# A top-2 mixture of experts in one loop over triples of 384 tokens, in a two-layer network on one core

**Trace summary.** How to read it: one execution, slowest core, us unless ns; L and a number is a source line. 1 busy time by engine, 2 the same in 40 slices (tenths; PEclk the granted TensorE clock), 3 DMA queues, 4 the chain that set the end, 5 groups by cost and what they waited for, 6 DMA issues and landing times. The chain is left out here.

```text
span 1254.5 us, 15894 instructions
## 1 busy us (share of the span) xinstructions
PE 1053.5 (84%) x5373; PEld 755.6 (60%) x5373; DVE 578.5 (46%) x1472; ACT 269.2 (21%) x582; POOL 171.6 (14%) x155
## 2 busy tenths in 40 slices
PE   1799999999999505999999999717899989899828
PEld 0355558744444205989988989613577866666526
DVE  4887760135443502554535545365441034845554
ACT  0232230111000103432332333102201122312230
POOL 0000103000000073340412415142000000000000
PEclk9799999999999757999999999958999997989959
DMA  8500012000000355163145145254001000000012
GB/s 273 214 1 1 1 61 93 2 1 0 1 0 1 142 140 185 52 235 124 55 162 185 49 169 187 69 152 150 1 2 34 1 1 1 1 1 2 1 43 82
DMA packets 41311, 90.11 MB, mean 72 GB/s; under 512 B 10379, under 2 KB 11460, under 8 KB 41246
## 3 DMA queue, kind: packets, MB, share of 16 engines
q1 hardware_dynamic: 23970, 49.64, 11.3%
q0 software_dynamic: 15968, 37.05, 9.1%
q10 hardware_dynamic: 1308, 2.56, 0.8%
HBM read 65.79 MB, written 23.41 MB: 71 GB/s over the span
## 5 line engine op out<-in xcount | busy, mean ns | idle before, releaser
L1036 PEld LDWEIGHTS bank<-slot_c,w_sb 128*128 128x128 f32 x1536 | 177.3, 194 | 3.0 <-DVE slot_c L1075 1.2
L1036 PE MATMUL bank<-slot_c,w_sb 128*128 128x128 f32 x1536 | 177.6, 277 | 0.8 <-DVE slot_c L1075 0.8
L1066 ACT ACTIVATE hid<-bank,b_sb 128x128 f32<-128x128 f32 x192 | 70.5, 367 | 203.1 <-PE bank L1036 202.9
L980 POOL TENSOR_TENSOR w_lo<-w_sb,w_hi 128x512 fp32r<-128x512 f32 x64 | 79.9, 1280 | 217.5 <-ACT w_hi L1054 217.5
L1085 DVE CAST hid_hi<-hid 128x128 fp32r<-128x128 f32 x192 | 62.3, 325 | 54.6 <-ACT hid L1066 54.6
L1045 PE MATMUL bank<-w_hi,hid_hi 128*128 128x512 f32 x192 | 77.2, 402 | 0.0
L1045 PE MATMUL bank<-w_lo,hid_hi 128*128 128x512 f32 x192 | 75.1, 391 | 0.0
L1045 PE MATMUL bank<-w_hi,hid_lo 128*128 128x512 f32 x192 | 74.8, 389 | 0.0
L242 PE MATMUL bank<-w_kv,xn_c 128*125 128x512 f32 x160 | 73.0, 599 | 0.0
L1323 PE MATMUL bank<-xn_c,qi 128*128 128x250 f32 x320 | 69.4, 380 | 2.8 <-PEq L1228 2.8
L1323 PEld LDWEIGHTS bank<-xn_c,qi 128*128 128x128 f32 x320 | 61.6, 193 | 10.7 <-issue 3.2
(11 more groups left out here) (302 smaller groups left out, 1791.3 us busy)
## 6 DMA issues: line engine op xcount, KB each, us to landing
w_sb<-in_L_ffn_w POOLq DMA_DIRECT2D x12, 2048.0 KB, 11.1
w_sb<-in_L_ffn_w SPq DMA_DIRECT2D x4, 2048.0 KB, 10.4
slots_x<-zeros SPq DMA_DIRECT2D x14, 512.0 KB, 5.6
slot_r<-slots_x SPq DMA_DIRECT2D x25, 256.0 KB, 2.8
slots_y<-y_sb SPq DMA_DIRECT2D x24, 256.0 KB, 2.0
out_x<-x_res SPq DMA_DIRECT2D x10, 250.0 KB
x_res<-in_x ACTq DMA_DIRECT2D x2, 1120.0 KB
w_kv<-in_L_mix_w_qkv SPq DMA_DIRECT2D x1, 2048.0 KB, 8.3
```

What stands on the lines that cost most here:

```text
L980: nc.gpsimd.tensor_tensor(w2_lo[:, e % 2, f], w2_sb[:, e % 2, f], w2_hi[:, e % 2, f].bitcast(F32), ALU.subtract).then_inc(s_wlo, 1)
L1036: ins = nc.tensor.matmul(hid_p[:, f % 4], w1_sb[:, q, b, f * P:(f + 1) * P], slot_c[:, b], start=b == 0, stop=b == KB - 1)
L1066: nc.scalar.activation(hid[:, f], hid_p[:, f % 4], ACT.Gelu, bias=b1_sb[:, q, f:f + 1]).then_inc(s_gelu, 1)
```

**Old kernel.**

| what | value |
|---|---|
| median of 3 runs | 1261.58 us (1259.54 to 1265.62) |
| profiled execution, its own time | 1256.42 us |
| its span | 1254.5 us |
| TensorE matmul busy | 1053.5 us (84%) |
| VectorE busy | 578.5 us (46%) |
| ScalarE busy | 269.2 us (21%) |
| GpSimd busy | 171.6 us (14%) |
| mean granted TensorE clock | 0.919 of full speed |

**Reference program.**

```python
scores = jax.nn.softmax(xf @ gate_w + gate_b, axis=-1)
top_w, top_i = jax.lax.top_k(scores, 2)
top_w = top_w / top_w.sum(axis=-1, keepdims=True)
combine = jnp.zeros((T, 8), xf.dtype).at[jnp.arange(T)[:, None], top_i].add(top_w)
out = jnp.zeros_like(xf)
for e in range(8):
    h = jax.nn.gelu(xf @ w1[e] + b1[e], approximate=False)
    out = out + combine[:, e:e + 1] * (h @ w2[e] + b2[e])
...
x = x + layer0_graph(xn) + layer0_attention(xn)
x = x + experts(layernorm(x))                 # the code above
x = x + layer1_graph(layernorm(x)) + layer1_attention(layernorm(x))
x = x + picked_expert(layernorm(x))
```

**Modification.** The experts run in one loop over triples of three times 128 tokens, all of one expert; an expert with more than 384 tokens has two or more. The expert's number is read from a table at each turn, and its weights are loaded for each triple into single buffers. Both layers are three fp32r products; the first has 384 columns, the second goes by parts of 128 tokens. VectorE and 20 small products build the inverse table, which says for each place of a triple which token stands there; three indirect DMAs gather a triple's rows from the stored rows, and three scatter its results to the tokens' own rows, first and second choice apart. The next layer loads those rows with plain DMAs. The filling with zeros goes away. The core of the diff:

```diff
-SLOTS = (2 * N - E0) // SLOT + E0 + 1
-SLOTS_SURE = 2 * N // SLOT + 1
+PARTS = 3
+TRI = PARTS * SLOT
+TRIPLES = (2 * N - 1) // TRI + E0
+SUBS = PARTS * (TRIPLES + 1)
...
+        rows_d = nc.dram_tensor("rows_d", (N, D), F32, kind="Internal").ap()
+        rows_y = nc.dram_tensor("rows_y", (2 * N + TRI, D), F32, kind="Internal").ap()
+        s_rows = sem("rows_stored")
...
-                        sp.dma_start(fill[:, c * width:(c + 1) * width], zeros[:]).then_inc(s_zfill, 16)
-                        sp.dma_start(spare[:, c * width:(c + 1) * width], zeros[:]).then_inc(s_zfill, 16)
...
+                    for c in range(2):
+                        sp.wait_ge(s_normed, NT + (c + 1) * HALF)
+                        tiles = slice(c * HALF, (c + 1) * HALF)
+                        for rows in (slice(0, EVEN), slice(EVEN, TP)):
+                            sp.dma_start(rows_d.rearrange("(t p) d -> p t d", p=TP)[rows, tiles], rows1[rows, tiles]).then_inc(s_rows, 16)
...
+            slot_r = place("slot_r", [P, PARTS, D], 20 * K)
...
+            w1_lo = place("w1_lo", [P, KB, F0], 40 * K, F32R)
+            w1_in = place("w1_in", [P, KB, F0], 40 * K)
...
+            w2_lo = place("w2_lo", [P, FB, D], 72 * K, F32R)
+            w2_in = place("w2_in", [P, FB, D], 72 * K)
...
+            hid_p = bank[:, 0:2, 0:TRI]
+            y_p = bank[:, 2:4, :]
+            turn_p = bank[:, 4:8, 0:TRI]
...
+            BY_POOL, BY_DVE = (0, 1, 2, 4, 5, 6), (3, 7)
...
+            def load_w1(sp, source):
+                for j in range(4):
+                    h, k = j // 2, 2 * (j % 2)
+                    sp.dma_start(w1_in[:, k:k + 2, h * D:(h + 1) * D], source[:, k:k + 2, h * D:(h + 1) * D]).then_inc(s_w1in[h], 16)
+            def w1_piece(tensor, h, b):
+                return tensor[:, b, h * D:(h + 1) * D]
+            def w1_high(act, n):
+                for h, b in W1_ORDER:
+                    if b == 0:
+                        act.wait_ge(s_w1in[h], 32 * n)
+                    nc.scalar.copy(w1_piece(w1_hi, h, b), w1_piece(w1_in, h, b)).then_inc(s_w1hi, 1)
+            def w1_low(eng, engine, h, b, done, n):
+                eng.wait_ge(s_w1hi, 8 * n - 8 + 4 * h + b + 1)
+                engine.tensor_tensor(w1_piece(w1_lo, h, b), w1_piece(w1_in, h, b), w1_piece(w1_hi, h, b).bitcast(F32),
+                                     ALU.subtract).then_inc(done, 1)
+            def gather(pool, part):
+                pool.indirect_dma_start(out=slot_r[:, part], out_offset=None, in_=rows_d,
+                                        in_offset=bass.IndirectOffsetOnAxis(ap=gather_now[:, part:part + 1], axis=0)
+                                        ).then_inc(s_xl, 16)
...
+                        pe.wait_ge(s_part, 1)
+                        for n in range(2 * NT):
+                            pe.wait_ge(s_spot, n // NT + 1)
+                            ins = nc.tensor.matmul(bank[:, 3, 0:SUBS], hot_spot[:, n], hot_part[:, n],
+                                                   start=n == 0, stop=n == 2 * NT - 1)
+                        ins.then_inc(s_inv_t, 1)
...
+                        chain(V.tensor_scalar(part_no[:], slot_row[:], -(SLOT - 1) / 2, 1.0 / SLOT, ALU.add, ALU.mult))
+                        chain(V.tensor_scalar(part_no[:], part_no[:], ROUND, None, ALU.add))
+                        chain(V.tensor_scalar(part_no[:], part_no[:], ROUND, None, ALU.subtract))
+                        chain(V.scalar_tensor_tensor(spot[:], part_no[:], -float(SLOT), slot_row[:], ALU.mult, ALU.add))
+                        wide = [TP, 2 * NT, SUBS]
+                        chain(V.tensor_tensor(hot_part[:], smallc[0:TP, 192:192 + SUBS].unsqueeze(1).to_broadcast(wide),
+                                              part_no[:].rearrange("p c t -> p (c t)").unsqueeze(2).to_broadcast(wide), ALU.is_equal))
+                        V.tensor_tensor(hot_part[:], hot_part[:], smallc[0:TP, 168:168 + 2 * NT].unsqueeze(2).to_broadcast(wide),
+                                        ALU.mult).then_inc(s_part, 1)
+                        for c in range(2):
+                            V.tensor_tensor(hot_spot[:, c * NT:(c + 1) * NT],
+                                            smallc[0:TP, 256:256 + P].unsqueeze(1).to_broadcast([TP, NT, P]),
+                                            spot[:, c].unsqueeze(2).to_broadcast([TP, NT, P]), ALU.is_equal).then_inc(s_spot, 1)
...
+                        dve.wait_ge(s_inv_t, 1)
+                        chain(V.tensor_scalar(token[:], bank[:, 3, 0:SUBS], ROUND, None, ALU.add))
+                        chain(V.tensor_scalar(token[:], token[:], ROUND, 1.0, ALU.subtract, ALU.subtract))
+                        chain(V.tensor_scalar(wrap[:], token[:], float(N), -float(N), ALU.is_ge, ALU.mult))
+                        V.scalar_tensor_tensor(gather_i[:], token[:], 0.0, wrap[:], ALU.max, ALU.add).then_inc(s_ids, 1)
+                        dve.wait_ge(s_ids, 1)
+                        chain(V.scalar_tensor_tensor(wrap[:], token[:], 0.0, smallc[:, 16:16 + SUBS],
+                                                     ALU.is_lt, ALU.mult))
+                        V.tensor_tensor(scatter_i[:], token[:], wrap[:], ALU.add).then_inc(s_ids, 1)
...
-                        pool.wait_ge(s_pl, 1)
-                        for i in range(NT):
-                            for c in range(2):
-                                pool.indirect_dma_start(
-                                    out=slots_x, out_offset=bass.IndirectOffsetOnAxis(ap=place_i[:, c, i:i + 1], axis=0),
-                                    in_=rows1[:, i], in_offset=None).then_inc(s_sc, 16)
-                        tables["pool"] = read_table(pool)
-                        pool.wait_ge(s_sc, 16 * 2 * NT)
...
+                    with sp.Fori(0, total) as g:
...
+                        e = expert_of(sp, g)
+                        w2 = t["L0_ffn_w2"][bass.ds(e, 1)].rearrange("a (b p) n -> p (a b) n", p=P)
+                        sp.wait_ge(s_yd, g * PARTS + 1)
+                        for j in range(4):
+                            sp.dma_start(w2_in[:, 2 * j:2 * j + 2], w2[:, 2 * j:2 * j + 2]).then_inc(s_w2in[j // 2], 16)
+                        sp.wait_ge(s_ye, g * PARTS + 1)
+                        sp.dma_start(b2_sb[:], t["L0_ffn_b2"][bass.ds(e, 1)].rearrange("a n -> (a n)").partition_broadcast(P)).then_inc(s_b2, 16)
+                        e = expert_of(sp, g + 1)
+                        sp.wait_ge(s_hd, g * FB + FB)
+                        load_w1(sp, t["L0_ffn_w1"][bass.ds(e, 1)].rearrange("a (b p) n -> p (a b) n", p=P))
+                        sp.wait_ge(s_gelu, g * FB + FB + 2)
+                        sp.dma_start(b1_sb[:], t["L0_ffn_b1"][bass.ds(e, 1)].rearrange("a p n -> (a p) n")).then_inc(s_b1, 16)
...
+                    with pool.Fori(0, total) as g:
...
+                        pool.wait_ge(s_xl, g * (16 * PARTS) + 16 * PARTS)
+                        pool.wait_ge(s_xt, g * KB + KB)
+                        nc.gpsimd.tensor_copy(gather_now[:], gather_i[:, bass.ds(g * PARTS + PARTS, PARTS)]).then_inc(s_now, 1)
+                        pool.wait_ge(s_now, g * 2 + 2)
+                        pool.sem_inc(s_passed, 1)
+                        for part in range(PARTS):
+                            gather(pool, part)
+                        for f in BY_POOL:
+                            pool.wait_ge(s_w2hi, g * FB + f + 1)
+                            nc.gpsimd.tensor_tensor(w2_lo[:, f], w2_in[:, f], w2_hi[:, f].bitcast(F32),
+                                                    ALU.subtract).then_inc(s_w2lo_pool, 1)
+                        for h in range(2):
+                            for b in (0, 2):
+                                w1_low(pool, nc.gpsimd, h, b, s_w1lo_pool, g + 2)
+                        nc.gpsimd.tensor_copy(scatter_now[:], scatter_i[:, bass.ds(g * PARTS, PARTS)]).then_inc(s_now, 1)
+                        pool.wait_ge(s_now, g * 2 + 3)
+                        pool.sem_inc(s_passed, 1)
+                        for part in range(PARTS):
+                            pool.wait_ge(s_ye, g * PARTS + part + 2)
+                            pool.sem_inc(s_passed, 1)
+                            pool.indirect_dma_start(
+                                out=rows_y, out_offset=bass.IndirectOffsetOnAxis(ap=scatter_now[:, part:part + 1], axis=0),
+                                in_=y_sb[:, part], in_offset=None).then_inc(s_ys, 16)
+                        pool.wait_ge(s_ys, g * (16 * PARTS) + 16 * PARTS)
+                        pool.sem_inc(s_sc, 1)
+                @block.tensor
+                def _(pe):
+                    def turn(n):
+                        pe.wait_ge(s_xl, n * (16 * PARTS))
+                        for b in range(KB):
+                            for part in range(PARTS):
```

(173 more changed lines are left out.)

204 lines of the change are left out of this document (45 added, 159 removed).

**Predicted.** TensorE was taken as the limit in the expert stage. The terms summed as 1261.6 + 21 (padding) + 10 (weight buffers and GpSimd) - 15 (ahead) - 2 (behind) = 1275.6, rounded to 1275 us, range 1254 to 1298.

**Outcome.** The kernel now needs 4.8% more time.

The change made the kernel slower: 1324.2 us median of 4 runs (1313.3 to 1325.99) against 1261.4 us before, a ratio of 1.0475 with a 95% interval of 1.0413 to 1.0537. A ratio leaves out runs more than 1.5% above the fastest of their own kernel, which further down concerns two of the four runs with all second-layer subtractions on GpSimd, the profiled one (1370.4 us) among them.

A forecast was written before the change was run, and what follows sets the result against it.

The forecast's parts named there:

- Slower: Sign of the whole kernel's change: slower by over 0.5%, given a chance of 0.66.
- GpSimd's chain: Expert stage: last scatter, next gathers, subtractions, again scatter, nearly a triple long; with reloaded single weight buffers +10 us.
- about 1 us per triple: Expert stage: extra cost of single weight buffers reloaded for every triple and of GpSimd's work sequence, +10 us in all.
- A triple without a stall: Expert stage on TensorE: 16.7 us for each of two layers plus 1.1 us of turns, 34.5 us.
- the first layer as three fp32r products of 384 columns: Expert stage: 96 first-layer products per triple take 16.7 us, against 21.4 us before.
- Ten triples: Expert stage: slots per expert rounded up to triples give 10 triples, 30 slots of work, costing 345 us.
- the padding: Expert stage: six slots of padding eat the cheaper layer's gain, +21 us against 324.4 us before.
- Ahead of the stage: Before the expert stage: one-hot work, 20 small products and three gathers landing by about 467 us replace 20 scatters, -15 us.
- Behind the stage: After the expert stage: plain loads replace indirect gathers, but last scatter and 2.5 MB precede the first tile, -2 us.

**Why the prediction was wrong.**

**The main cause.** Slower was right, and the size was not: 1324.2 us measured, 1275 us forecast, outside the range of 1254 to 1298 us. The 62.8 us come in the main from a stall that the forecast did not have, worth 52.5 of the 69.5 us by which the profiled spans differ: VectorE is held while GpSimd subtracts. VectorE's subtraction of 128x512 weights takes 0.68 us alone and took up to 8.4 us beside six of GpSimd's (7.46 us without a pause), and TensorE's second layer waits for it in nine of the ten triples. With GpSimd's wait for the scatters moved behind the next triple's gathers and second-layer subtractions, and the same work on the same engines, every triple takes 34.3 us and the kernel 1266.7 us, 57.5 us less. With all of GpSimd's weight subtractions given to VectorE, so that nothing holds it, they take 0.68 us each and the kernel takes 1284.3 us.

**The step that failed.** The forecast said that single weight buffers and GpSimd's chain (scatter, gathers, subtractions, scatter) cost "about 1 us per triple", 10 us in all. They cost 52.5 us: ten triples take 396.6 us where ten of the first, unstalled one would take 344.1 us. The 1 us came with no working. The chain was seen, and compared with the length of a triple; what was missed is that it does not have to be longer than a triple to do harm. It had only to push GpSimd's six subtractions to 14.5 us into the triple, where VectorE has the last hidden blocks and its share of the weights to do; without the wait for the scatters they start 7.6 us into it. VectorE, and what GpSimd does to it, stands nowhere in that term. Of the 52.5 us TensorE stood 31.2 us waiting for VectorE's subtractions and 7.1 us for gathers; about 8 us more, by estimate, are its granted clock, 0.98 of full speed over the stage against 1.00 with the stall gone. That a stall would cost clock as well was not in the forecast either. That slower was right owes much to this stall: with it gone the kernel is 0.45% slower than before, not 5%.

The Trainium skill, in SBUF — State Buffer under "Who interferes with whom", states that GpSimd uses VectorE's second pair of SBUF ports, locked for a whole instruction, and that "Issue order, not op shape, decides who blocks." The exclusion agrees with these traces. Its length is more than one instruction here, and the measurement decides: with all eight second-layer subtractions on GpSimd a cast of 0.36 us on VectorE lasted 14.2 us, through twelve of GpSimd's instructions. Nor does the order of the records show who blocks: the 8.4 us subtraction is recorded 0.34 us ahead of GpSimd's first and ends after the sixth. What the traces cannot show is the lock itself.

**Terms that held.** A triple without a stall was forecast at 34.5 us and takes 34.4 us: the first layer as three fp32r products of 384 columns runs at the pitch of the 512-column ones, by columns (16.7 us against 16.4 us in the first triple, for the same number of columns). Ten triples was right too, and so was the padding: even with the stall gone, the stage takes 347.9 us against 324.4 us before, +23.4 us, where the forecast had +21 us. The cheaper first layer does not pay for six more slots of work.

**Ahead of the stage** 21.8 us were saved, not 15 us: the first turn starts at 460.5 us and no longer at 482.3 us. Not all of it need be the inverse table's: the products that rank the tokens, ahead of it, start at 430.6 us in place of 433.2 us. The turn starts 4.6 us after the last of the three gathers was issued (460.5 and 455.9 us); the forecast had them land at 467 us.

**Behind the stage** the forecast had -2 us, and 14.7 us were lost: 462.5 us from the last expert product to the end, 447.7 us before. The next layer's first turn comes 2.8 us later in that stretch than before, and then VectorE waits 10.4 us for weights and biases that were asked for in one queue with the results. With those loads put ahead, the second half of the results came as much later, and the stretch stayed at 461.3 us. So the forecast looked at the first tile alone, and plain loads that fetch half of all results before the first tile can start gave back what they saved. From 880 to 900 us the 16 DMA engines are busy all the time and move 242 GB/s; in the kernel before, from 820 to 840 us, they are busy for 0.57 of it and move 157 GB/s. That the bytes to be loaded are the limit fits these figures and both orders of loads; no run changed the bytes alone, so this cause stays open.

**The sum as it is.** In the profiled spans: -21.8 us ahead, +24.0 us of stage without stalls (padding, and 4.4 us from the first turn to the first product), +52.5 us of stalls and what comes with them, +14.7 us behind, together +69.5 us with rounding. With the stalls taken away by the moved wait the kernel stands 0.45% above the one before (0.08% to 0.82%).

**What to carry to other kernels.**

Where VectorE and GpSimd work on SBUF in the same stretch, don't add up their busy times each by itself: 0.68 us became 8.4 us here. Look at when each must be done, and keep GpSimd's long runs of arithmetic out of the stretch in which another engine waits for VectorE. A blocking wait in an engine's program delays everything behind it, also what has nothing to do with it: a wait for the landing of results belongs where the buffer is needed again. When units of work grow from 128 to 384 rows, count the padding first: 24 slots became 30, and with no stall left the stage was still 23.4 us longer, in spite of the cheaper products.

**What the runs showed of the hardware.**

- VectorE was not held by one GpSimd instruction at a time. Beside back-to-back subtractions on GpSimd it waited in some stretches through six or twelve of them (8.35 us, 14.22 us), in others it got in after each (1.44 to 1.8 us for instructions of 0.36 to 0.68 us). What decides between the two isn't settled by these runs.
- GpSimd itself lost little: 1.25 us for a subtraction with VectorE held (six in 7.46 us), 1.45 us where the two took turns (six in 8.72 us).
- Both kinds of VectorE instruction were held, the subtraction of two SBUF tiles (0.68 us alone for weights, 0.56 us for a hidden block, held for up to 8.4 us) and the cast of one (0.36 us alone, held for 14.2 us).
- The landing of the last scatter of a triple held GpSimd about 7 us each time, 62.8 us in nine waits.
- A stalled TensorE lost clock too: behind waits of 1.6 and 2.5 us in the second triple its granted clock fell to 0.50 of full speed, 1.2 GHz, and second-layer products came every 0.42 us in place of every 0.23 us. It fell so in five of the nine stalled triples, and in none with the stall gone.
